# Gathered rows of fourteen pairs turned by VectorE through DRAM instead of by TensorE

### What does this kernel compute?

```python
x = x + gru(cond, x)                      # recurrent over t
# layer 2: tokens go to 16 experts by hash, with a capacity of 512 rows
buf = zeros(E*C + 1, D).at[slot].set(xk)
h = square(relu(einsum('ecd,edf->ecf', buf, w_key)))
out_pad = concat(einsum('ecf,efd->ecd', h, w_value), zero_row)
y = out_pad[slot].reshape(B, T, D)        # a gather of rows
x = x + sigmoid(xr @ w_recept) * y
# layer 3, recurrent over t
gate = sigmoid(h @ Wh.T + x_t @ Wz.T + b); h = tanh(h * (1 - alpha) + gate * x_t)
x = x + hs
# layer 4, recurrent over t
h = tanh(h @ Wh + (x_t @ Wx + b)); x = x + hs
```

### What does the change do?

The rows of pairs 18 to 31 (`YV = 18`) are no longer transposed by TensorE. SyncE stores the gathered rows of such a pair to a DRAM buffer `ytok` and reads them back in four DMAs, which permute blocks of 32 columns across partitions. VectorE then transposes the 32x32 blocks into the PSUM bank that TensorE wrote before. GpSimd gathers these pairs five pairs ahead instead of four, and SyncE issues the hop of pair n+5 in front of the store of pair n.

```diff
--- before.py
+++ after.py
@@ -65,6 +65,7 @@
 MIX = 19
 LAG = 3
 TURN = T - 3
+YV = 18
 Q = P // 4
 
 
@@ -79,7 +80,7 @@
     return end > 2 if not isinstance(m, int) else start <= m < end
 
 
-def build(nc, x, cond, ids, cmats, mats, smats, vecs, w_key, w_value, out, turned, rows, yrows):
+def build(nc, x, cond, ids, cmats, mats, smats, vecs, w_key, w_value, out, turned, rows, yrows, ytok):
     with ExitStack() as ctx:
         scope = [ctx]
 
@@ -173,6 +174,7 @@
             x3s = sb("x3s", [P, 2, 2, K, B], F32R)
             rr_on = sb("rr_on", [P, (NP - EARLY) * 2 * W])
             yrow = sb("yrow", [P, 4, D])
+            yblk = sb("yblk", [P, 2, 2 * D])
             h2 = sb("h2", [P, 2, W])
             h3 = sb("h3", [P, 4, W])
             leak = sb("leak", [P, K])
@@ -222,6 +224,7 @@
         ry_first, x2_first = sem("ry_first"), sem("x2_first")
 
         gath = [sem(f"gath{i}") for i in range(4)]
+        y_sent, y_in = [sem("y_sent0"), sem("y_sent1")], [sem("y_in0"), sem("y_in1")]
         dx2_ready, xr_ready, xr_hi, xr_lo = sem("dx2_ready"), sem("xr_ready"), sem("xr_hi"), sem("xr_lo")
         rec_mm, rec_sig, yT_mm, ry_ready = sem("rec_mm"), sem("rec_sig"), sem("yT_mm"), sem("ry_ready")
         x2_ready, x2_hi, x2_lo = sem("x2_ready"), sem("x2_hi"), sem("x2_lo")
@@ -322,6 +325,14 @@
                 pair_c(2 * i + 1, 1, i, False)
             for n in range(NP - AHEAD, NP + 2):
                 pair_c(n, n % 2, n // 2, True)
+
+        def by_vector(n, ahead):
+
+            return n >= YV if isinstance(n, int) else not ahead
+
+        def hops(n):
+
+            return n // 2 - YV // 2 if isinstance(n, int) else n
 
         block = ctx.enter_context(nc.Block())
 
@@ -419,12 +430,31 @@
                 sp.wait_ge(x3_ready, 2 * n + 2)
                 sp.dma_start(out[:, bass.ds(n * 2 * W, 2 * W)], xs[:, pair(n)]).then_inc(stored[q], 16)
 
-            store_x3(0, 0, 0)
-            store_x3(1, 1, 0)
-            with sp.Fori(1, NP // 2 - 1) as i:
-                store_x3(2 * i, 0, i)
-                store_x3(2 * i + 1, 1, i)
-            store_x3(NP - 2, 0, NP // 2 - 1)
+            def send_y(n):
+
+                q = n % 2
+                for s in range(2):
+                    sp.wait_ge(gath[2 * q + s], 16 * (n // 2 + 1))
+                wait_past(sp, y_in[q], 64 * hops(n))
+                sp.dma_start(ytok[q, :, :], yrow[:, 2 * q:2 * q + 2, :].rearrange("b s d -> b (s d)"))\
+                  .then_inc(y_sent[q], 16)
+
+            def load_y(n):
+
+                q = n % 2
+                sp.wait_ge(y_sent[q], 16 * (hops(n) + 1))
+                if n >= YV + 2:
+                    sp.wait_ge(yT_mm, 2 * n - 2)
+                for i in range(4):
+                    sp.dma_start(yblk[i * Q:(i + 1) * Q, q, :].rearrange("c (f j a) -> c f j a", f=2 * K, a=Q),
+                                 ytok[q, :, :].rearrange("(j c) (f i a) -> i c f j a", c=Q, i=4, a=Q)[i])\
+                      .then_inc(y_in[q], 16)
+
+            for n in range(NP - 1):
+                if YV <= n + 5 < NP:
+                    send_y(n + 5)
+                    load_y(n + 5)
+                store_x3(n, n % 2, n // 2)
             for t in range(T - 2, T):
                 sp.wait_ge(out_ready, t - (T - 2) + 1)
                 sp.dma_start(out[:, t * W:(t + 1) * W], xs[:, at(t)]).then_inc(last_stored, 16)
@@ -717,7 +747,7 @@
                         turn_y(3, 1, s, 2)
                 if exists(n + 1):
                     proj2(n + 1, 1 - q)
-                if exists(n + 3):
+                if exists(n + 3) and not by_vector(n + 3, ahead):
                     turn_y(n + 3, 1 - q, 0, i + 2 + q)
                     if full:
                         turn_y(n + 3, 1 - q, 1, i + 2 + q)
@@ -728,7 +758,7 @@
                     step2(2 * n + 1, q, 1)
                 if exists(n - 1):
                     proj3(n - 1, 1 - q)
-                if exists(n + 3) and not full:
+                if exists(n + 3) and not full and not by_vector(n + 3, ahead):
                     turn_y(n + 3, 1 - q, 1, i + 2 + q)
                 if ahead and exists(n + RA, start=RA):
                     receptance(n + RA, xrs[parity(q)], REC[parity(q)])
@@ -1462,6 +1492,13 @@
                 dve.wait_ge(rec_sig, n + 1)
                 dve.tensor_tensor(rr_of(n), Y[q][:, :], rr_of(n), ALU.mult).then_inc(ry_ready, 1)
 
+            def turn_y(n, q, done):
+
+                dve.wait_ge(y_in[q], 64 * (done + 1))
+                dve.wait_ge(yT_mm, 2 * n)
+                dve.wait_ge(ry_ready, n - 1)
+                dve.transpose(Y[q][:, :], yblk[:, q, :]).then_inc(yT_mm, 2)
+
             def low_x2(n):
                 dve.wait_ge(x2_hi, n)
                 low(flat(x2s, LO), xs[:, pair(n)], flat(x2s, HI), x2_lo)
@@ -1520,6 +1557,8 @@
                     deltas(n + RA + 1, parity(q))
                 if ahead and exists(n + RA + 1, start=RA + 1):
                     mix_r(n + RA + 1, parity(q), 2)
+                if exists(n + 3) and by_vector(n + 3, ahead):
+                    turn_y(n + 3, 1 - q, i + 1 + q - YV // 2)
 
             def first_y(s):
 
@@ -1630,7 +1669,10 @@
 
                 t, u = 2 * n + s, 2 * q + s
                 wait_past(pool, gath[u], done * 16)
-                wait_past(pool, yT_mm, t - 3)
+                if n - 2 < YV:
+                    wait_past(pool, yT_mm, t - 3)
+                else:
+                    pool.wait_ge(y_sent[q], 16 * (hops(n - 2) + 1))
                 pool.indirect_dma_start(yrow[:, u, :], None, yrows,
                                         bass.IndirectOffsetOnAxis(slot_i[:, t:t + 1], axis=0),
                                         bounds_check=zero_row, oob_is_err=False).then_inc(gath[u], 16)
@@ -1645,9 +1687,10 @@
                                accum_op=ALU.add).then_inc(summed[q], 16)
 
             def pair_c(n, q, i):
-                if exists(n + 4):
-                    for s in range(2):
-                        gather(n + 4, q, s, i + 2)
+                for m in (n + 4, n + 5):
+                    if 0 <= m < NP and (m < YV) == (m == n + 4):
+                        for s in range(2):
+                            gather(m, m % 2, s, m // 2)
                 if exists(n - 2, end=NP - 1):
                     add_h3(n - 2, q, i - 1)
 
@@ -1701,7 +1744,8 @@
     turned = nc.dram_tensor("turned", (T * B, D), F32, kind="Internal").ap()
     rows = nc.dram_tensor("rows", (NSLOT, D), F32, kind="Internal").ap()
     yrows = nc.dram_tensor("yrows", (NSLOT + 1, D), F32, kind="Internal").ap()
-    build(nc, *args, out, turned, rows, yrows)
+    ytok = nc.dram_tensor("ytok", (2, P, 2 * D), F32, kind="Internal").ap()
+    build(nc, *args, out, turned, rows, yrows, ytok)
     r = run_bass_kernel_spmd(nc, [laid], core_ids=[0])
     got = r.results[0]["out"]
     return got.reshape(P, T, K, B).transpose(3, 1, 2, 0).reshape(B, T, D)
```

### Where does the old version spend its time?

The page is one execution under the profiler, slowest core; times in us unless marked ns, Lnnn a source line. Parts: engine busy times, 40 slices in busy tenths (PEclk is TensorE's granted clock), DMA queues, the critical chain, the costliest instruction groups (busy, mean ns, idle before and its releaser), DMA issues.

```text
span 775.2 us, 18588 instructions
## 1 busy us (share of the span) xinstructions
PE 763.2 (98%) x6182; PEld 743.8 (96%) x6182; DVE 620.7 (80%) x1439; ACT 500.0 (64%) x1196; POOL 227.7 (29%) x233
## 2 busy tenths in 40 slices
PE   9999999999999999999999999999999999999997
PEld 8999999999999999989999999998999999999996
DVE  5788777777777777869899999988888887777773
ACT  6455655555555555767777777765766766666664
POOL 2112664333333333400000000025344344444411
PEclk9999999999999999999999999999999999999999
DMA  9956665463333333266665675323345445455543
GB/s 329 339 128 175 178 192 143 123 190 86 82 82 82 81 82 82 66 174 191 203 182 170 192 214 165 107 74 104 83 87 113 87 87 113 99 112 119 122 82 68
DMA packets 119060, 104.44 MB, mean 135 GB/s; under 512 B 72675, under 2 KB 97770, under 8 KB 118883
## 3 DMA queue, kind: packets, MB, share of 16 engines
q1 hardware_dynamic: 107970, 78.32, 34.9%
q0 software_dynamic: 10608, 24.77, 15.1%
q10 hardware_dynamic: 432, 0.79, 0.3%
HBM read 54.30 MB, written 49.68 MB: 134 GB/s over the span
## 4 chain that ended last, share of the span: by engine, by line
PE 92%; DVE 3%; DMA 2%; ACT 1%; issue 1%; SPq 0%; ACTq 0%; DVEq 0%; POOLq 0%
PE bank L451 36%; PE bank L472 31%; PE bank L610 12%; PE bank L596 11%; PE bank L642 2%; DMA wsrc<-smats 1%; DMA ein<-rows 1%; DMA yrow<-yrows,slot_i 0%; DMA rows<-ein,slot_i 0%; DMA yrows<-yo 0%; DVE xs L1475 0%; DVE wr_g L1161 0%; DVE rr L1463 0%; DVE pos L1149 0%; DVE bank L1185 0%
## 5 line engine op out<-in xcount | busy, mean ns | idle before, releaser
L451 PE MATMUL bank<-h,wm 128*128 128x128 f32 x2032 | 248.7, 276 | 0.5 <-ACT h L1035 0.4
L451 PEld LDWEIGHTS bank<-h,wm 128*128 128x128 f32 x2032 | 237.5, 192 | 1.4 <-ACT h L1035 0.8
L472 PE MATMUL bank<-xsp,wr_g 128*128 128x256 f32 x1152 | 166.6, 289 | 0.3 <-DVE wr_g L1161 0.2
L472 PEld LDWEIGHTS bank<-xsp,wr_g 128*128 128x128 f32 x1152 | 144.2, 189 | 0.8 <-DVE wr_g L1161 0.4
L1634 POOL DMA_INDIRECT yrow<-yrows,slot_i x64 | 72.1, 1127 | 212.0 <-DMA yrows<-yo 191.5
L1588 POOL TENSOR_TENSOR xs<-xs,h 128x256 f32<-128x256 f32 x63 | 45.5, 723 | 185.7 <-DVE h L1334 177.2
L610 PEld LDWEIGHTS bank<-wvr,hidr 128*128 128x128 f32 x768 | 94.3, 192 | 1.2
L610 PE MATMUL bank<-wvr,hidr 128*128 128x256 f32 x768 | 94.7, 283 | 0.0
L596 PE MATMUL bank<-einr,wkr 128*128 128x512 f32 x384 | 90.1, 391 | 0.0
L596 PEld LDWEIGHTS bank<-einr,wkr 128*128 128x128 f32 x384 | 71.1, 188 | 14.0
L1597 POOL DMA_INDIRECT rows<-ein,slot_i x64 | 75.8, 1185 | 14.3 <-issue 11.5
(11 more groups left out here) (155 smaller groups left out, 1246.8 us busy)
## 6 DMA issues: line engine op xcount, KB each, us to landing
rows<-zeros SPq DMA_DIRECT2D x4, 2048.0 KB
wkv<-w_key SPq DMA_DIRECT2D x16, 512.0 KB, 4.2
wkv<-w_value SPq DMA_DIRECT2D x16, 512.0 KB, 5.0
out<-xs SPq DMA_DIRECT2D x31, 256.0 KB, 3.0
out<-h POOLq DMA_DIRECT2D x31, 256.0 KB, 4.1
turned<-quad SPq DMA_DIRECT2D x244, 32.0 KB, 1.8
ein<-turned SPq DMA_DIRECT2D x61, 128.0 KB, 2.1
ein<-rows SPq DMA_DIRECT2D x60, 128.0 KB, 2.8
```

Of the source, the lines that this page charges most:

```text
L451: mm = pe.matmul(dst(o), w[:, k, o * P:(o + 1) * P], rhs(k), start=start and o == 0 and k == 0, stop=k == K - 1, skip_group_check=True)
L472: mm = pe.matmul(pair_of(bk)[:, o, :, :], wr_of(m)[:, m % 3, a, k, o * P:(o + 1) * P], rhs(b, k), start=not seeds and (o, k, a, b) == (0, ...
```

### How long did it take before?

| | before |
|---|---|
| median of three runs | 776.45 us |
| profiled execution, its time | 776.96 us |
| span of the trace | 775.2 us |
| TensorE (PE) busy | 763.2 us (98%) |
| VectorE (DVE) busy | 620.7 us (80%) |
| ScalarE (ACT) busy | 500.0 us (64%) |
| GpSimd (POOL) busy | 227.7 us (29%) |
| TensorE transposes L642, 128 instructions | first at 521.3 us, last at 744.9 us |
| gathers L1634, 64 issues | 3.9 us to landing |
| stores out<-xs, 256 KB each | 3.0 us to landing |
| accumulating stores out<-h, 256 KB each | 4.1 us to landing |

### Did it help?

Change in run time: +0.62%.

The changed kernel takes 781.74 us, median of five runs (781.44 to 784.29), against 777.3 us of the kernel before on the same chip: a ratio of 1.0062, 95% interval 1.0048 to 1.0075. It is slower by 0.6%, where 771.2 us was forecast. The profiled execution took 781.74 us, its span is 780.0 us against 775.2.

What follows compares the result with a forecast made beforehand. TensorE's own instruction list was taken to bound the last stage; fourteen pairs each 0.37 us shorter save 5.2 us, with nothing else changed, so 776.45 - 5.2 gives 771.2 us, between 769.8 and 777.5.

Steps and rivals of the forecast that it cites:

- TensorE's list sets the pace, and dropping the four transposes saves 0.37 us a pair: Pairs of the last stage: TensorE never rests; a pair falls from 6.85 to 6.48 us, 14 x 0.37 = 5.2 us.
- VectorE has room for its transpose at the pair's end: Each changed pair's end: one 128x512 VectorE transpose, about 0.70 us, fits where VectorE waits 1.41 us for the sigmoid.
- the 0.34 worked out: VectorE's wait for the sigmoid expected to stay at a pair's end: 1.41 - 0.37 - 0.70 = 0.34 us.
- The read-back is issued two pairs ahead, so the hop is not on the chain: Last stage's DRAM hop: read-back issued some 13 us ahead of use; gather, store and load do not stand on the chain.
- The strongest way to the other side is the DMA engines at their limit, with 780 us: Rival, changed pairs: hop traffic fills DMA engines, pair takes 7.1 us instead of 6.85; less likely than not, slower 0.22.

### Why was the prediction wrong?

The forecast was 771.2 us, a gain of 5.2; measured were 781.7 us against 777.3 for the kernel before, a loss of 0.6%.

**Main cause.** SyncE's in-order list became longer than a pair. In the changed kernel it issues the sending store, stands about 4 us until that store has landed in DRAM, issues four read-backs in 2.7 us, then the output store: 7.90 us a round on average, where a pair of TensorE's work takes 6.5. The read-backs start two pairs ahead, so the first four transposes of the fourteen do not wait; then the lead is used up, and nine more wait 15.7 us in all on VectorE, whose later work, and TensorE's behind it, is late with them. Sending one pair while reading back the previous one, with four DRAM slots instead of two and the same bytes, gave 773.3 us instead of 781.7; issuing the output store during the standing gave 772.0 and 773.4. With either, no transpose waits for a read-back.

**TensorE's list sets the pace, and dropping the four transposes saves 0.37 us a pair.** In the changed kernel this held until 684 us; then SyncE set the pace. The saving is right in kind, a little too large. With the output store issued during the standing, and so the read-back in time, a pair takes 6.52 us (twelve intervals between VectorE's transposes, 662.85 to 741.07 us) against 6.85: 0.33 us, and 14 x 0.33 = 4.6 us. The three runs with the read-back in time gained 3.8, 5.2 and 3.8 us over the kernel before. The 0.37 came from the kernel's last pairs.

**VectorE has room for its transpose at the pair's end.** Right: it took 0.72 us, put at 0.70 by the expert stage's. Where the read-back was in time, 0.53 to 0.59 us of VectorE's wait for the sigmoid remained in most pairs and 0.40 at the least, more than the 0.34 worked out.

**The read-back is issued two pairs ahead, so the hop is not on the chain.** This is the step that failed. It was read from the program's order as a fixed lead of some 13 us. Measured from the issue of a pair's first read-back to its transpose, the lead was 12.0, 9.9, 8.4 and 6.3 us in the first four pairs, and the next nine transposes waited; with the output store issued during the standing it stayed at 7.2 us or more. A lead is kept only if the engine that issues gets through its round within a pair, and SyncE's round was never summed. The trace of the kernel before would have given a warning, not a verdict: 256 KB stores landed in 3.0 us, and their issue took 0.34 us, as did that of a read-back in the expert stage (duration in ns, least, median and most, in the kernel before):

```profile
L420 SPq DMA_DIRECT2D out<-xs x31: 338/343/373, 532.4 to 759.1; - x31
L359 SPq DMA_DIRECT2D ein<-rows x60: 327/342/770, 333.1 to 491.0; - x60
```

That makes 3.0 + 4 x 0.34 + 0.34 = 4.7 us, under the 6.5. In place the landing took 4.0 us and each read-back 0.64, together some 2.2 us more, and the output store mostly 0.57 us and up; with the gaps between the issues and some longer landings the round averaged 7.90.

**The strongest way to the other side is the DMA engines at their limit, with 780 us.** The time came out near by luck; the mechanism did not hold. The share was 0.78 in the changed kernel from 685 to 745 us, and 0.89 and 0.90 in those with the read-back in time, which move the same bytes and end 8 to 10 us earlier. The loss was in an engine that stood, not in the engines that moved the data. The hop's load may have lengthened the store's landing from 3.0 to 4.0 us, which no run separates. With 3.0 a round would, by my estimate, be 7.90 - 1.0 = 6.9 us, near the 6.83 that the lead still covered when the output store was issued during the standing; so the load may have a part in the standing.

The order itself has to stay: the Trainium skill, "DMA: Bandwidth & Descriptors", section "Rules for kernel authors", asks to wait for a store's completion before issuing a DMA that reads what it wrote, and, to overlap a DMA with compute, to issue it early and wait for it late. The trace agrees with the second rule, here with other DMA issues in place of compute: with a whole round put between send and read-back, the read-backs follow a send by 0.43 us and the standing for that store is gone.

### What carries over to other kernels?

When a transfer through DRAM is added, sum the issuing engine's own round (issues, and every landing that it stands for) and set it against the period of the loop; a lead of some iterations only postpones a round that is too long, here by four pairs. Put a round of other work between a store and the DMA that reads it back, with as many DRAM slots as that needs, or at least the engine's other issues. The DMA share did not tell the two cases apart: here one of 0.78 went with late transfers, and one of 0.9 with transfers in time.

### What did the runs show of the hardware?

- A read-back of 64 KB in 512 pieces of 128 bytes kept SyncE for 0.64 us (568/636/752 ns), one of the expert stage, 128 KB in 512 pieces of 256 bytes, for 0.34. The Trainium skill, "Perfetto Trace Analysis", section "DMA Instruction — HWDGE (DVE, Sync)", says that such a row ends when the descriptors have been generated and the sequencer is free, and holds no data movement; the rows agree, as the read-backs landed only after 4.1 us. Why an equal number of pieces took twice as long was not tried.
- The sending store landed in a median 4.0 us, where the output stores of the kernel before, of the same 256 KB, took 3.0. What part of this is the load of the queue was not separated; with the standing removed it was 4.0 too.
- The DMA engines carried 184 GB/s at a share of 0.90 over 60 us in which TensorE was busy throughout (sending store and read-back a round apart), against 111 GB/s at 0.53 before.
